# Top-k threshold search: flags as the stationary operand, and the floor accumulated in PSUM

### What does this kernel compute?

```python
x = x + xattn(layernorm(x), ctx)             # x: (4, 1024, 256), ctx: (4, 64, 256)
xn = layernorm(x)
probs = softmax(xn @ gate_w)                 # (4, 1024, 8)
top_p, top_idx = top_k(probs transposed to (4, 8, 1024), 256)
xin = xn gathered by top_idx                 # (4, 8, 256, 256)
y = gelu(xin @ w1) @ w2 * top_p              # H = 1024
x = x + scatter_add(y, top_idx)
```

### What was edited?

`over` is laid out as chunk, then candidate, batch and expert, and is now the stationary operand: a one-column matmul with ones puts the 112 counts of a half (7 candidates x 2 batches x 8 experts) on 112 partitions. VectorE turns them into 112 flags of one column, `reached`. TensorE multiplies these flags, broadcast to 128 columns, by a constant matrix `raise_by` (the round's step where partition and column belong to the same pair), which adds the number of reached candidates times the step to the floor in PSUM, on all partitions. VectorE adds the steps to this floor to get the next candidates. The eight matmuls of a half are released in two parts, by two comparisons over four chunks each for both batches. The keys lie by half, chunk, batch and expert. The first candidates of each five rounds are a constant; the loop over rounds on TensorE is unrolled. New constants are set up at the start, on GpSimd and VectorE.

```diff
-        step_wide = sb("step_wide", [P, ROUNDS, KT + 1, E], I32)
-        step_bits = sb("step_bits", [P, ROUNDS, KT + 1, E], I16)
+        step_bits = sb("step_bits", [P, ROUNDS, KT, E], I16)
+        first_cand = sb("first_cand", [P, KT, HB, E], I16)
+        same_pair = sb("same_pair", [P, HB * E], F32)
+        raise_by = sb("raise_by", [P, ROUNDS, HB * E], F16)
...
-        upper = sb("upper", [P, B, TC, E], I32)
-        lower = sb("lower", [P, B, TC, E], I32)
-        key = sb("key", [P, B, TC, E], I16)
-        above_found = sb("above_found", [P, B, TC, E], F32)
-        floor_ = sb("floor", [P, B, E], I16)
+        upper = sb("upper", [P, 2, TC, HB, E], I32)
+        lower = sb("lower", [P, 2, TC, HB, E], I32)
+        key = sb("key", [P, 2, TC, HB, E], I16)
+        above_found = sb("above_found", [P, 2, TC, HB, E], F32)
         found = sb("found", [P, B, E], I32)
         last_bits = sb("last_bits", [P, B, E], I32)
-        cand = sb("cand", [P, 2, KT + 1, HB, E], I16)
-        over = sb("over", [P, B, TC, KT * E], F16)
-        reached = sb("reached", [P, B, E, KT + 1], F32)
+        cand = sb("cand", [P, 2, KT, HB, E], I16)
+        over = sb("over", [P, 2, TC, KT, HB * E], F16)
+        reached = sb("reached", [P, 2], F16)
...
         def counts(h):
 
-            return bank[h][:, 0:HB * (KT + 1) * E].rearrange("p (k b e) -> p k b e", b=HB, e=E)
+            return bank[h][0:NQ, 0:1]
+
+        def floors(h):
+
+            return bank[2 + h][:, 0:HB * E]
...
+            for r in range(ROUNDS):
+                step = 2 ** (BITS - RB * (r + 1))
+                pool.iota(step_bits[:, r], [[step, KT], [0, E]], base=step, channel_multiplier=0).then_inc(steps_set, 1)
+            pool.iota(first_cand[:], [[2 ** (BITS - RB), KT], [0, HB * E]], base=2 ** (BITS - RB),
+                      channel_multiplier=0).then_inc(steps_set, 1)
...
-            with pe.Fori(0, 2 * ROUNDS) as r:
-                for h in range(2):
-                    for b in range(HB):
-                        pe.wait_ge(over_ready[h][b], r + 1)
-                        for c in range(TC):
-                            t = pe.matmul(counts(h)[:, 1:, b], onesb[:], over[:, h * HB + b, c, :].rearrange("p (k e) -> p k e", e=E),
-                                          start=(c == 0), stop=(c == TC - 1))
+            def count(h, q, n):
+                pe.wait_ge(over_ready[h][q], n + 1)
+                for c in range(q * HT, (q + 1) * HT):
+                    t = pe.matmul(counts(h), over[:, h, c].rearrange("p k n -> p (k n)"), onesb[:, 0:1],
+                                  start=(c == 0), stop=(c == TC - 1), skip_group_check=True)
+                if q == 1:
                     t.then_inc(counted[h], 1)
+
+            def raise_floor(h, n):
+                r = n % ROUNDS
+                pe.wait_ge(reached_ready[h], n + 1)
+                pe.matmul(floors(h), reached[0:NQ, h:h + 1].to_broadcast([NQ, P]), raise_by[0:NQ, r],
+                          start=(r == 0), stop=True, skip_group_check=True).then_inc(raised[h], 1)
+
+            pe.wait_ge(raise_ready, ROUNDS)
+            for n in range(2 * ROUNDS):
+                count(0, 0, n)
+                count(0, 1, n)
+                raise_floor(0, n)
+                count(1, 0, n)
+                count(1, 1, n)
+                raise_floor(1, n)
...
+            dve.wait_ge(consts, N_CONST)
+            dve.tensor_reduce(same_pair[0:NQ], identf[0:NQ, 0:NQ].rearrange("p (k n) -> p n k", k=KT), AX.X,
+                              ALU.add).then_inc(pair_ready, 1)
+            dve.wait_ge(pair_ready, 1)
+            for r in range(ROUNDS):
+                dve.tensor_scalar(raise_by[0:NQ, r], same_pair[0:NQ], float(2 ** (BITS - RB * (r + 1))), None,
+                                  ALU.mult).then_inc(raise_ready, 1)
...
-            def try_bits(h, r, n):
-                full = [P, KT + 1, HB, E]
-                steps = step_bits[:, r] if isinstance(r, int) else step_bits[:, bass.ds(r, 1)].rearrange("p r k e -> p (r k) e")
-                dve.tensor_tensor(cand[:, h], half(floor_, h).unsqueeze(1).to_broadcast(full),
-                                  steps.unsqueeze(2).to_broadcast(full), ALU.bitwise_or).then_inc(cand_ready[h], 1)
-
-            def compare(h, b, n):
-                dve.wait_ge(cand_ready[h], n + 1)
-                dve.tensor_tensor(
-                    half(over, h)[:, b].rearrange("p c (k e) -> p c k e", k=KT),
-                    half(key, h)[:, b].unsqueeze(2).to_broadcast([P, TC, KT, E]),
-                    cand[:, h, 1:, b].unsqueeze(1).to_broadcast([P, TC, KT, E]), ALU.is_ge).then_inc(over_ready[h][b], 1)
+                return ap.rearrange("p c b e -> p (c b e)")
+
+            def pairs(ap):
+                return ap.rearrange("p c b e -> p c (b e)")
+
+            def prob_bits(h):
+                return half(prob, h).bitcast(I32).rearrange("p b c e -> p c b e")
+
+            def compare(h, q, n):
+                if n % ROUNDS:
+                    dve.wait_ge(cand_ready[h], n - n // ROUNDS)
+                tried = cand[:, h] if n % ROUNDS else first_cand[:]
+                chunks = slice(q * HT, (q + 1) * HT)
+                full = [P, HT, KT, HB * E]
+                dve.tensor_tensor(over[:, h, chunks], pairs(key[:, h])[:, chunks].unsqueeze(2).to_broadcast(full),
+                                  tried.rearrange("p k b e -> p k (b e)").unsqueeze(1).to_broadcast(full),
+                                  ALU.is_ge).then_inc(over_ready[h][q], 1)
 
             def keep_reached(h, n):
                 dve.wait_ge(counted[h], n + 1)
-                dve.scalar_tensor_tensor(out=half(reached, h).rearrange("p b e k -> p k (b e)"),
-                                         in0=counts(h).rearrange("p k b e -> p k (b e)"), scalar=float(CAP),
-                                         in1=cand[:, h].rearrange("p k b e -> p k (b e)"),
-                                         op0=ALU.is_ge, op1=ALU.mult).then_inc(reached_ready[h], 1)
-
-            def raise_floor(h, n, to=None):
-                dve.wait_ge(reached_ready[h], n + 1)
-                dve.tensor_reduce(half(floor_ if to is None else to, h), half(reached, h), AX.X,
-                                  ALU.max).then_inc(floor_ready[h], 1)
-
-            def half_round(h, r, n, n_other):
-                keep_reached(h, n)
-                compare(1 - h, HB - 1, n_other)
-                raise_floor(h, n)
-                dve.wait_ge(floor_ready[h], n + 1)
-                try_bits(h, r + 1, n + 1)
-                for b in range(HB - 1):
-                    compare(h, b, n + 1)
-
-
+                dve.tensor_scalar(reached[0:NQ, h:h + 1], counts(h), float(CAP), None, ALU.is_ge).then_inc(reached_ready[h], 1)
+
+            def candidates(h, n):
+                full = [P, KT, HB, E]
+                dve.wait_ge(raised[h], n)
+                dve.tensor_tensor(cand[:, h], floors(h).rearrange("p (b e) -> p b e", b=HB).unsqueeze(1).to_broadcast(full),
+                                  step_bits[:, n % ROUNDS].unsqueeze(2).to_broadcast(full), ALU.add).then_inc(cand_ready[h], 1)
 
             def rounds(n0):
-                for r in range(ROUNDS - 1):
-                    half_round(0, r, n0 + r, n0 + r)
-                    half_round(1, r, n0 + r, n0 + r + 1)
-
+                for n in range(n0, n0 + ROUNDS - 1):
+                    keep_reached(0, n)
+                    compare(1, 1, n)
+                    candidates(0, n + 1)
+                    compare(0, 0, n + 1)
+                    keep_reached(1, n)
+                    compare(0, 1, n + 1)
+                    candidates(1, n + 1)
+                    compare(1, 0, n + 1)
...
+            def take_floor(h, n, to):
+                dve.wait_ge(raised[h], n)
+                dve.tensor_copy(half(to, h).rearrange("p b e -> p (b e)"), floors(h)).then_inc(floor_taken[h], 1)
...
+            dve.wait_ge(steps_set, ROUNDS + 1)
             dve.wait_ge(normed, 6)
-            dve.tensor_scalar(flat(upper[:]), flat(prob[:].bitcast(I32)), BITS, None,
-                              ALU.logical_shift_right).then_inc(upper_ready, 1)
-            for h in range(2):
-                dve.memset(counts(h)[:, 0], float(T))
-            dve.wait_ge(bits_ready, ROUNDS + 1)
-            dve.wait_ge(upper_ready, 1)
-            dve.tensor_copy(flat(key[:]), flat(upper[:])).then_inc(key_ready[0], 1)
-            try_bits(0, 0, 0)
-            try_bits(1, 0, 0)
+            upper_bits(0)
+            upper_bits(1)
+            first_key(0)
             dve.wait_ge(key_ready[0], 1)
-            for b in range(HB):
-                compare(0, b, 0)
-            for b in range(HB - 1):
-                compare(1, b, 0)
-            dve.tensor_scalar(flat(lower[:]), flat(prob[:].bitcast(I32)), 2 ** BITS - 1, None,
-                              ALU.bitwise_and).then_inc(lower_ready, 1)
+            compare(0, 0, 0)
+            compare(0, 1, 0)
```

(91 more changed lines are left out.)

### What does the profiler show before the change?

The page is one execution under the profiler, slowest core; times in us unless marked ns, Lnnn a source line. Parts: engine busy times, 40 slices in busy tenths (PEclk is TensorE's granted clock), DMA queues, the critical chain, the costliest instruction groups (busy, mean ns, idle before and its releaser), DMA issues.

```text
span 494.2 us, 9498 instructions
## 1 busy us (share of the span) xinstructions
PE 456.9 (92%) x3225; PEld 409.2 (83%) x3225; DVE 304.5 (62%) x806; ACT 213.2 (43%) x523; POOL 191.1 (39%) x183
## 2 busy tenths in 40 slices
PE   8899376579999999999999999999999999999992
PEld 7787255468998999988999999899899989999992
DVE  3898799866565547555754575457545654664450
ACT  2478696022354245424542454245335523542331
POOL 3433400240472255317450835182528143822332
PEclk9999755599999999999999999999999999999998
DMA  8974853025151724253343426241705071513231
GB/s 283 358 243 152 274 210 144 12 77 171 45 87 18 196 55 76 71 141 65 65 119 94 76 55 166 56 76 44 210 24 86 22 212 40 79 18 37 23 42 21
DMA packets 35666, 52.44 MB, mean 106 GB/s; under 512 B 3009, under 2 KB 28994, under 8 KB 35138
## 3 DMA queue, kind: packets, MB, share of 16 engines
q1 hardware_dynamic: 22400, 34.37, 20.8%
q0 software_dynamic: 12288, 17.08, 20.0%
q10 hardware_dynamic: 962, 0.80, 0.5%
HBM read 35.17 MB, written 16.92 MB: 105 GB/s over the span
## 4 chain that ended last, share of the span: by engine, by line
PE 83%; DVE 9%; ACT 2%; DMA 2%; issue 1%; POOL 1%; SPq 0%; DVEq 0%; POOLq 0%; ACTq 0%
PE wide L894 37%; PE bank L885 35%; PE bank L717 4%; DVE over L1139 2%; PE wide L803 2%; PE bank L778 2%; DMA x_all<-in_x_dram 2%; ACT ysb L588 2%; DVE reached L1146 1%; PE bank L860 1%; DVE cand L1134 1%; PE bank L931 1%; DVE floor L1153 1%; POOL out_dram L499 1%; PE bank L894 1%
## 5 line engine op out<-in xcount | busy, mean ns | idle before, releaser
L499 POOL DMA_INDIRECT out_dram<-ysb,sidx x64 | 103.2, 1613 | 111.8 <-ACT ysb L670 95.6
L894 PE MATMUL wide<-w2hi,hhi 128*128 128x256 f32 x504 | 145.6, 289 | 0.0
L894 PE MATMUL wide<-w2hi,hlo 128*128 128x256 f32 x504 | 142.6, 283 | 0.0
L894 PE MATMUL wide<-w2lo,hhi 128*128 128x256 f32 x504 | 142.4, 282 | 0.0
L657 ACT ACTIVATE hraw<-bank 128x512 f32<-128x512 f32 (+1 forms) x136 | 77.5, 571 | 131.9 <-PE bank L885 125.5
L491 POOL DMA_INDIRECT xg<-xn_rows,gidx x64 | 65.6, 1024 | 150.2 <-issue 87.9
L1315 DVE CAST hhi<-hraw 128x512 fp32r<-128x512 f32 (+1 forms) x136 | 57.1, 420 | 93.3 <-ACT hraw L657 92.3
L894 PEld LDWEIGHTS wide<-w2hi,hhi 128*128 128x128 f32 x504 | 95.5, 189 | 3.7
L894 PEld LDWEIGHTS wide<-w2lo,hhi 128*128 128x128 f32 x504 | 95.2, 189 | 3.3
L894 PEld LDWEIGHTS wide<-w2hi,hlo 128*128 128x128 f32 x504 | 95.1, 189 | 0.0
L1317 DVE TENSOR_TENSOR hlo<-hraw,hhi 128x512 fp32r<-128x512 f32 (+1 forms) x136 | 90.3, 664 | 4.7
(11 more groups left out here) (180 smaller groups left out, 459.4 us busy)
## 6 DMA issues: line engine op xcount, KB each, us to landing
raw<-in_w_dram SPq DMA_DIRECT2D x16, 1024.0 KB
xn_rows<-x_all SPq DMA_DIRECT2D x4, 1060.0 KB, 4.0
raw<-in_x_turned_dram SPq DMA_DIRECT2D x8, 512.0 KB, 8.8
x_all<-in_x_dram SPq DMA_DIRECT2D x8, 512.0 KB, 10.5
out_dram<-x_all SPq DMA_DIRECT2D x8, 512.0 KB, 4.1
xg<-xn_rows,gidx POOLq DMA_INDIRECT x64, 3.1
out_dram<-ysb,sidx POOLq DMA_INDIRECT x64
ctxT<-in_ctx_turned_dram ACTq DMA_DIRECT2D x1, 256.0 KB, 3.7
```

What stands on the lines that cost most here:

```text
L499: pool.indirect_dma_start(out=out_rows, out_offset=at, in_=ysb[g][:, i, :], in_offset=None, compute_op=ALU.add).then_inc(rows_added, 16)
L894: t = pe.matmul(y_tile(g, i, last), hh[s % 4][:, at:at + P], w[:, j, :], start=(j == 0 and m == 0 and (alone or i % 2 == 0)), stop=(j == H ...
```

### How fast was the old version?

| what | value |
|---|---|
| median of three runs | 495.81 us (494.19 to 497.26) |
| profiled execution: time, span | 495.94 us, 494.2 us |
| PE busy | 456.9 us (92%) |
| DVE busy | 304.5 us (62%) |
| ACT busy, POOL busy | 213.2 us, 191.1 us |
| 60.5 to 76 us: DVE, PE busy, of 15.50 us | 14.53 us, 10.69 us |
| 76 to 90 us: DVE, PE busy, of 14 us | 12.96 us, 10.51 us |
| granted PE clock from 60.5 to 90 us | 0.50 |
| granted PE clock from 94 to 104 us | 0.84 |
| shares of the chain that ended last: PE, DVE | 83%, 9% |

### What was expected?

The prediction took VectorE to bound the kernel where the change acts. Savings of 6.4 us over twenty half rounds and another 0.8 sum to 7.2 us, giving likeliest 488.6 us, between 486.0 and 492.5.

### Faster or slower?

Change in run time: -0.88%.

The changed kernel takes 492.09 us (median), against 495.81 us before: ratio 0.9912, 95% interval 0.9888 to 0.9937. A second comparison, made later beside the experiments, gave 491.33 us against 497.30 us and a ratio of 0.9889 (0.9851 to 0.9927). It is about 1% faster, by the medians 3.7 us in the first comparison and 6.0 us in the second.

A forecast was written before the change was run, and what follows sets the result against it.

The forecast's parts named there:

- That VectorE bounded the search before: In the search before the change, VectorE was taken as the bound, its five instructions taking 1.40 us per half round.
- The test at 0.10 us: On VectorE, the test against the capacity reads one column instead of 128; its step was put at 0.10 instead of 0.22.
- The two comparisons unchanged at 0.31 each: On VectorE in each half round, both comparisons keep 448 elements and stay at 0.31 us each.
- the danger named in the forecast: Comparison or candidate sum on VectorE runs at half rate: 10 us more, kernel at 498.6 us; slower was given 0.06.
- The candidate sum at 0.26 us: On VectorE in each half round, the sum that makes new candidates stays near 0.26 us.
- The return trip to TensorE between test and candidates: New in each half round: 0.39 us with two small matmuls, mostly covered by a 0.31 us comparison; 0.10 us added.
- VectorE's part was forecast at 1.08 us: Per changed half round: 0.98 us of VectorE work plus 0.10 for the return trip, instead of 1.40 us.
- that TensorE's part fits underneath: In the search, TensorE's sixteen count matmuls take 1.08 us and fit under VectorE's 1.40 us half round.
- Twenty half rounds at 0.32 us each: Over the search, twenty half rounds, all on the path, each save 0.32 us: 6.4 us.
- The ends of the search at 0.8 us: Fewer matmuls behind the last comparison before each final test, and no first candidates, give another 0.8 us.
- That the set-up hides behind the load of Wq: At the kernel's start, the extra set-up hides behind the load of Wq.
- That the rest only shifts: Everything after the search is bound by TensorE and only shifts.

### Why was the prediction right in its direction and too high in its gain?

Forecast were 488.6 us (486.0 to 492.5) and a gain of 7.2 us; measured were 492.09 us and 3.7 us, inside the range but half the gain (in a second comparison 491.33 us and 6.0 us). A gain of over 1% was given 0.74; the measured ratio, 0.9912 (0.9888 to 0.9937), lies within 1%, which was given 0.20; the 0.9889 of the second comparison is just over. The search itself gained 4.37 us in the traces.

**The main cause.** The search runs in half rounds: on VectorE the test of one half's counts, its new candidates and the comparisons, on TensorE the count of the flags. Before, it ran at the pace of VectorE: five instructions per half round, two of them waiting for the result of the one ahead, 1.40 us, with TensorE's count free beneath (with half of the count matmuls left out of the kernel before it stayed at 1.40 us). The change took the max-reduction and most of the test off this list, so that VectorE's part could run in 1.06 us. But the half round came down to 1.19 us only, because TensorE took over: test 0.17, the matmul that raises the floor 0.19 and eight count matmuls 0.75 us, with short gaps between them, in series. The eight cost that much because the flags of 112 columns load slowly as the stationary operand: 213 ns, against 105 ns when sixteen zero columns fill them to 128. This filler brought the half round to 1.06 us and the search from 26.51 to 23.71 us (the kernel from 491.33 to 489.72 us by the medians, with intervals that overlap). With half of the slow count matmuls left out of the changed kernel, the half round fell to the same 1.06 us.

Point by point:

- That VectorE bounded the search before, in a half round of 1.40 us: right.
- The test at 0.10 us: it takes 0.07 to 0.08. The two comparisons unchanged at 0.31 each: right, 388 ns long as against 391; the danger named in the forecast, a comparison or the candidate sum at half rate, did not come.
- The candidate sum at 0.26 us: it takes 0.31 in its new form, with a float32 floor read from PSUM, 0.05 us more.
- The return trip to TensorE between test and candidates, with 0.10 us uncovered: 0.06 to 0.07 us remain. So VectorE's part was forecast at 1.08 us and could run in 1.06; that these are so near is partly luck, as the terms missed by -0.03, +0.05 and -0.04 us.
- **The step that failed:** that TensorE's part fits underneath. The forecast checked this only for the old matmuls, whose stationary operand was 128 wide, and took the new return trip as two small matmuls. In the new order the other half's eight count matmuls stand behind the floor matmul, and nothing of the series test, floor matmul and counts overlaps with itself. It added 0.13 us to each half round: 1.19 us where VectorE's part alone would take 1.06.
- Twenty half rounds at 0.32 us each, 6.4 us: between the first and the last test lie nineteen distances, and seventeen of them are ordinary half rounds. These seventeen went from 23.79 to 20.21 us, 3.58 us. With the filler they took 17.90 us.
- The ends of the search at 0.8 us: 0.79 us, so near by luck. 0.36 us were gained ahead of the first test, 0.28 at the passage from the upper to the lower bits (2.65 to 2.37 us from test to test there), 0.06 in the last half round (1.25 to 1.19) and 0.09 behind the last test. In the last half round, where fewer matmuls were to bring their gain, the eight slow loads ate it up; with the filler it took 0.81 us.
- With the loads fast, the forecast gain of the search came: with the filler the search took 30.88 - 23.71 = 7.17 us less than before.
- That the set-up hides behind the load of Wq: right, the search starts at 59.16 us against 59.42.
- That the rest only shifts: nearly. The stretch from the thresholds to the first index list took 0.36 us longer, and what follows took 1.33 us less in the profiled execution. The second does not go with the search: the kernel before needed 399.55 us there and, with half of its count matmuls left out, 491.9 - 94.08 = 397.82 us; the changed kernel with the zero columns added needed 399.58. It is no part of the explained gain.

### What carries over to other kernels?

When an instruction is taken from the engine that bounds a loop, the gain ends where the next series through the loop begins: add up the other engine's chain in the new program order (signal, matmul, loads behind it), not its busy time in the old one. If what becomes a stationary operand can be 128 columns wide, try filling it up, with its elements side by side: float16 flags of 112 columns took twice as long to load here as of 128 (213 against 105 ns), and another operand of 128 columns whose elements lay eight apart took 162 ns. All three are at a granted clock of 0.50. Price an instruction with what comes behind it: a reduction of the same form cost 0.31 us where its successor waited for its result, and 0.19 us where it did not.

### What did the runs show of the hardware that was not expected?

- A stationary operand of 128x112 float16 took 213 ns to load, one of 128x128 105 ns, both at a granted clock of 0.50; the matmuls stood 0.094 and 0.049 us apart. Whether the width does it or the spacing of the chunks that goes with it, no run separates.
- The first `place`, VectorE's instruction behind two small matmuls that follow the search, started after 0.38 us of idle time in the kernel before (also with half of its count matmuls left out), in the changed kernel with the filler and in the one with the reduction put back, but after 0.74 us in the changed kernel, with two count matmuls ahead of the floor matmul and with half of its count matmuls left out. This makes the 0.36 us by which the stretch from the thresholds to the first index list grew. The profile puts the idle time down to the second matmul, but the chain shows otherwise. Changed kernel, then the one with the filler (start, length):

```profile
86.79 0.04 PE bank L878
...
86.88 0.40 issue
```

```profile
85.89 0.04 PE bank L878
...
85.98 0.04 issue
```

In both, VectorE's queue has passed its wait 0.05 us after TensorE's last piece (86.83 to 86.88 us, and 85.93 to 85.98). Then `place` starts 0.40 us later in the changed kernel and 0.04 us later with the filler, in time for which the profile shows no wait. So the 0.36 us lie on VectorE's side. The three programs with 0.74 us have 785 counted VectorE instructions each, those with 0.38 us have 786, 801 and 806. What makes the 0.36 us stays open; no run isolated it.
